# A causal mask carried in the idle contraction rows of the decay matmuls, with two reorderings elsewhere

## The edit

The gates stage now builds, on GpSimd, two 128x128 bf16 patterns, and spreads each over the 16 heads of `aml` and `amr`, which now have 128 rows and two copies (the second by DMA). The decay matmul then contracts over 128 rows: 6 as before and 122 that hold the causal mask. The causal matmul is gone. The last columns of a chunk, which the 122 rows do not reach, are set to zero by VectorE after the multiplication (`clear`), with a small dummy instruction ahead of it, and the matmul with the values waits for that. The queries of the first two batches stay where attention reads them, so their copies by DMA fall away. In the gates VectorE evaluates the polynomial of log(1+e) before it waits for ScalarE's logarithm, and one activation table is loaded ahead. In the last step of the mixture the output products of the expert before stand behind the first third of the last expert's hidden products, with ScalarE's, VectorE's and GpSimd's parts moved to fit; and an output product waits for the third of the hidden rows that it reads rather than for all three.

```diff
+    c.eng.wait_ge(*log_ready)
     c.link(nc.vector.copy_predicated(log_u, mask.bitcast(U32), poly))
...
-            dve.wait_ge(e_ready, 2)
-            log1p_exp(nc, c, e[:, :, :], lu[:, :, :], poly[:, :, :], mask[:, :, :])
+            dve.wait_ge(e_ready, 1)
+            log1p_exp(nc, c, e[:, :, :], lu[:, :, :], poly[:, :, :], mask[:, :, :], (e_ready, 2))
...
             nc.scalar.activation(g.tanh[:, :], g.branch[:, :], ACT.Tanh).then_inc(tanh_ready, 1)
+            nc.scalar.preload_act_table_set("natural_log_exp_and_others")
...
-            nc.gpsimd.memset(g.aml[:, :, :], 1.0)
-            nc.gpsimd.memset(g.amr[:, :, :], 1.0)
+            c = Chain(pool, pool_chain)
+            for rows, outs, steps in ((maskl, g.aml, ((ALU.not_equal, MASKED, -5, 1, [[-1, P]], 0),
+                                                      (ALU.is_ge, MASKED, P - 2, -1, [[0, P - SPARE - 1]], SPARE + 1))),
+                                      (maskr, g.amr, ((ALU.is_gt, 1.0, 6, -1, [[1, P]], 0),))):
+                c.link(nc.gpsimd.memset(rows[:, :], 0.0))
+                for compare, fill, base, sign, pattern, lo in steps + ((ALU.is_ge, 1.0, -6, 1, [[0, P]], 0),):
+                    c.link(nc.gpsimd.affine_select(out=rows[:, lo:P], in_=rows[:, lo:P], compare_op=compare, fill=fill,
+                                                   base=base, pattern=pattern, channel_multiplier=sign))
+                nc.gpsimd.tensor_copy(outs[0][:, :, :], rows[:, :].rearrange("p (o t) -> p o t", o=1).broadcast_to(
+                    [P, NH, P])).then_inc(masks_ready, 1)
...
+            for k, rows in enumerate((g.aml, g.amr)):
+                sp.wait_ge(masks_ready, k + 1)
+                sp.dma_start(rows[1][:, :, :], rows[0][:, :, :]).then_inc(masks_kept, 16)
...
-                sp.dma_start(qst[u][:, :, :], g.qT_all[:, bass.ds(b * DC, DC), :]).then_inc(q_in[u], 16)
+                if b < 2:
+                    sp.sem_inc(q_in[u], 16)
+                else:
+                    sp.dma_start(qst[u][:, :, :], g.qT_all[:, bass.ds((b - 2) * DC, DC), :]).then_inc(q_in[u], 16)
...
-                    nc.tensor.matmul(out[:, gg * P:(gg + 1) * P], aml[32 * c:32 * c + 6, h, :], amr[32 * c:32 * c + 6, h, :],
-                                     start=(gg == 0), stop=(gg == 3), skip_group_check=True)
-                nc.tensor.matmul(out[:, :], g.identb[:, :], g.causal[:, :, :].rearrange("p a t -> p (a t)"), start=False,
-                                 stop=True, skip_group_check=True).then_inc(filled, 1)
+                    last = nc.tensor.matmul(out[:, gg * P:(gg + 1) * P], aml[c][:, h, :], amr[c][:, h, :], start=True, stop=True)
+                last.then_inc(filled, 1)
...
                 pe.wait_ge(v_ready, 2 * b + c + 1)
+                pe.wait_ge(cleared, 4 * i + r + 1)
...
+            def clear(i, r):
+
+                c, lo = r % 2, P - 32
+                dve.wait_ge(c_done, 16 * i + 4 * r + 4)
+                nc.vector.tensor_tensor(g.none[:, 0:1], g.none[:, 1:2], g.none[:, 2:3], ALU.mult)
+                wide = lambda t: t[lo:P, :].rearrange("p (o t) -> p o t", o=1).broadcast_to([32, NH, P - SPARE])
+                nc.vector.copy_predicated(dec[c][lo:P, :, :, SPARE:P].rearrange("p k g t -> p (k g) t"),
+                                          wide(g.corner).bitcast(U32), wide(g.zeros)).then_inc(cleared, 1)
...
                 for k in range(4):
                     weigh(i, r, k, decay_use(i, r, k))
+                clear(i, r)
                 if r >= 1:
                     take(i, r - 1)
...
-                    pe.wait_ge(hl_ready, 3 * u.q + 3)
                     pe.wait_ge(wh2, 2 * u.wset + 2)
...
+                    if j == 0:
+                        pe.wait_ge(hl_ready, 3 * u.q + k + 1)
...
+                    if m == 0 and soon:
+                        for j in range(2):
+                            back(before, j)
...
+                if soon:
+                    if not after:
+                        split2(u)
+                    for j in range(2):
+                        stage(before, j)
...
+                    if s == 2 and soon:
+                        give(k - 1, 0)
+                        give(k - 1, 1)
```

More of the change, by code:

```diff
@@ L30 @@
 MASKED = -1e30
+SPARE = P - 6
 SMALL_E = 0.01
@@ L101, in _ @@
                                            base=0, pattern=[[-1, P]], channel_multiplier=1))
[L102 to L106, removed]
+            c.link(nc.gpsimd.memset(g.none[:, :], 0.0))
+            c.link(nc.gpsimd.memset(g.zeros[:, :], 0.0))
+            c.link(nc.gpsimd.memset(g.corner[:, :], 0.0))
+            c.link(nc.gpsimd.affine_select(out=g.corner[:, :], in_=g.corner[:, :], compare_op=ALU.is_ge,
+                                           fill=1.0, base=SPARE, pattern=[[1, P - SPARE]], channel_multiplier=-1))
             c.link(nc.gpsimd.memset(g.before[:, :], 1.0))
@@ L323, in copy @@
                     nc.scalar.activation(xT[k][:, :, :], psT[k][:, :, :], ACT.Copy).then_inc(xt_ready, 1)
-                    nc.scalar.activation(g.qT_all[:, bass.ds(n * DC, DC), :], psT[k][:, :, :],
-                                         ACT.Copy).then_inc(emptied, 1)
+                    to = g.qst[k][:, :, :] if r == 0 else g.qT_all[:, bass.ds((n - 2) * DC, DC), :]
+                    nc.scalar.activation(to, psT[k][:, :, :], ACT.Copy).then_inc(emptied, 1)
             def sums(i, r):
@@ L355, in _, with log1p_exp @@
             run(act, step, keep)
-def log1p_exp(nc, c, e, log_u, poly, mask):
+def log1p_exp(nc, c, e, log_u, poly, mask, log_ready):
     nc.vector.tensor_scalar(mask, e, SMALL_E, None, ALU.is_lt)
@@ L383, in gate_stage @@
         parts = a.sb("gparts", [P, 2, 2, 3, S], BF16)
+        maskl, maskr = [a.sb("gmask" + n, [P, P], BF16) for n in "lr"]
+        pool_chain, masks_ready, masks_kept = map(a.sem, ("gt_pool", "gt_masks_ready", "gt_masks_kept"))
         psE = [a.ps(f"gpsE{k}", [P, 3, P]) for k in range(2)]
@@ L477, in _ @@
             sp.wait_ge(saved, 96)
+            sp.wait_ge(masks_kept, 32)
 def attention_stage(nc, g, d):
@@ L484, in attention_stage @@
         kT = [a.sb(f"kT{u}", [P, DC, S]) for u in range(2)]
-        qst = [a.sb(f"qst{u}", [P, DC, S]) for u in range(2)]
+        qst = g.qst
         ctxs = [a.sb(f"ctxs{u}", [P, 2, D]) for u in range(2)]
@@ L503, in attention_stage @@
         (filled, emptied, v_ready, qk_done, c_done, inter_done, back_done, sq_ready, o_taken, red_done, ve_ready,
-         x_done, t_ready, kk_ready, qsc_ready, state_zero, weights_set, y_ready, state_done, state_taken, chain, pch, ach) = map(
+         x_done, t_ready, kk_ready, qsc_ready, state_zero, weights_set, y_ready, state_done, state_taken, cleared, chain, pch, ach) = map(
             a.sem, ["at_" + n for n in (
@@ L507, in attention_stage @@
                 "red_done", "ve_ready", "x_done", "t_ready", "kk_ready", "qsc_ready", "state_zero", "weights_set", "y_ready", "state_done",
-                "state_taken", "chain",
+                "state_taken", "cleared", "chain",
                 "pool", "act")])
@@ L567, in load_decay @@
             def load_decay(b, c):
-                lo = 32 * c
-                sp.dma_start(aml[lo + 3:lo + 6, :, :], d.am[0][:, bass.ds(b, 1), :, c * P:(c + 1) * P].rearrange(
+                sp.dma_start(aml[c][3:6, :, :], d.am[0][:, bass.ds(b, 1), :, c * P:(c + 1) * P].rearrange(
                     "q b h t -> q (b h) t")).then_inc(am_in[c], 16)
-                sp.dma_start(amr[lo:lo + 3, :, :], d.am[1][:, bass.ds(b, 1), :, c * P:(c + 1) * P].rearrange(
+                sp.dma_start(amr[c][0:3, :, :], d.am[1][:, bass.ds(b, 1), :, c * P:(c + 1) * P].rearrange(
                     "q b h t -> q (b h) t")).then_inc(am_in[c], 16)
@@ L784, in weigh @@
                 dk = dec[c][:, k, :, :].rearrange("p a t -> p (a t)")
-                nc.vector.scalar_tensor_tensor(out=dk, in0=psQ[:, k, :], scalar=SCALE, in1=dk,
-                                               op0=ALU.mult, op1=ALU.mult).then_inc(c_done, 1)
+                weighed = nc.vector.scalar_tensor_tensor(out=dk, in0=psQ[:, k, :], scalar=SCALE, in1=dk, op0=ALU.mult, op1=ALU.mult)
+                weighed.then_inc(c_done, 1)
+            def clear(i, r):
[5 more added lines that the diff above has]
+                                          wide(g.corner).bitcast(U32), wide(g.zeros)).then_inc(cleared, 1)
             def take(i, r):
@@ L1080, in walk @@
                     list(step(expert(i, r - 1), expert(i, r), expert(i, r + 1)))
-            list(step(expert(LOOPS, R0 - 1), expert(LOOPS, R0), None))
+            list(step(expert(LOOPS, R0 - 1), expert(LOOPS, R0), None, True))
         @block.sync
@@ L1203, in back, with step @@
                 last.then_inc(y_done, 1)
-            def step(before, u, after):
+            def step(before, u, after, soon=False):
                 for m in range(FC):
@@ L1212, in step @@
                     yield
+                    if m == 0 and soon:
```

(40 more changed lines are left out.)

## The program it belongs to

```python
log_f = log_sigmoid(fg); F = cumsum(log_f)            # fg, ig: gates, 16 heads
log_D = where(tril, F_t - F_s, -inf) + ig_s           # s <= t only
D = exp(log_D - max_s(log_D))
C = (q @ k.T) / sqrt(32) * D
h = C / (maximum(abs(C.sum(-1)), exp(-max)) + 1e-6) @ v   # then a norm per head, ln_scale
# mixture: 16 experts, top 2 of each token, 256 rows per expert, and one shared expert
h = silu(rows @ W1.T) * (rows @ W3.T)                 # 352 hidden columns
out[token] += weight * (h @ W2.T)
```

## Where the time went without the edit

| what | value |
|---|---|
| time, median of 3 runs (lowest to highest) | 823.45 us (821.46 to 826.2) |
| the profiled execution: its own time, its span | 822.99 us, 821.2 us |
| TensorE busy | 720.1 us (88%) |
| VectorE busy | 503.7 us (61%) |
| ScalarE busy | 418.2 us (51%) |
| GpSimd busy | 387.2 us (47%) |
| matmuls of L614 (the causal mask), busy | 51.8 us in 128 |

### One profiled run, no edit

The page is one execution under the profiler, slowest core; times in us unless marked ns, Lnnn a source line. Parts: engine busy times, 40 slices in busy tenths (PEclk is TensorE's granted clock), DMA queues, the critical chain, the costliest instruction groups (busy, mean ns, idle before and its releaser), DMA issues.

```text
span 821.2 us, 20216 instructions
## 1 busy us (share of the span) xinstructions
PE 720.1 (88%) x7408; PEld 607.1 (74%) x7408; DVE 503.7 (61%) x992; ACT 418.2 (51%) x849; POOL 387.2 (47%) x587
## 2 busy tenths in 40 slices
PE   0874089999999998299999999999999999999993
PEld 0542057677767766178889999899999999999992
DVE  4772726667676766786525979443465767676740
ACT  0765336666666665443436323222456666666651
POOL 3111145778777776332211254214236575757553
PEclk9998559999999999599999999999999999999997
DMA  7882183545353530448772321332468888888854
GB/s 257 275 276 88 45 248 109 145 132 163 117 174 109 171 105 3 156 154 306 247 249 102 103 98 57 93 101 68 160 229 213 259 217 256 218 254 220 253 122 51
DMA packets 90720, 135.57 MB, mean 165 GB/s; under 512 B 16720, under 2 KB 44112, under 8 KB 90672
## 3 DMA queue, kind: packets, MB, share of 16 engines
q1 hardware_dynamic: 74128, 107.41, 39.8%
q0 software_dynamic: 7168, 17.04, 10.4%
q10 hardware_dynamic: 9376, 10.49, 3.9%
HBM read 92.32 MB, written 34.21 MB: 154 GB/s over the span
## 4 chain that ended last, share of the span: by engine, by line
PE 52%; DVE 3%; DMA 2%; POOL 1%; ACT 1%; issue 0%; SPq 0%; POOLq 0%; ACTq 0%
PE psH L1184 31%; PE psY L1201 15%; PE psT L1164 2%; PE psR L1225 2%; DMA xT<-over13l 1%; PE psT L1233 1%; DVE xnorm L1591 1%; DMA out<-ystage,sidx 1%; DVE xl L1414 1%; DVE stats L1482 1%; POOL out L1680 1%; PE psG L1240 1%; DVE over13h L1591 1%; ACT over13l L1362 0%; DVE over2l L1582 0%
## 5 line engine op out<-in xcount | busy, mean ns | idle before, releaser
L1184 PE MATMUL psH<-xh,w13h 128*128 128x256 f32 (+1 forms) x768 | 222.7, 290 | 3.0 <-DVE w13l L1426 3.0
L1184 PE MATMUL psH<-xh,w13l 128*128 128x256 f32 (+1 forms) x768 | 216.6, 282 | 0.0
L1184 PE MATMUL psH<-xl,w13h 128*128 128x256 f32 (+1 forms) x768 | 216.0, 281 | 0.0
L1648 POOL TENSOR_TENSOR hl<-sg,hh 128x256 fp32r<-128x256 f32 (+1 forms) x96 | 78.5, 823 | 212.8 <-ACT hh L1299 212.3
L1184 PEld LDWEIGHTS psH<-xh,w13h 128*128 128x128 f32 (+1 forms) x768 | 138.6, 180 | 12.2 <-issue 7.6
L1184 PEld LDWEIGHTS psH<-xl,w13h 128*128 128x128 f32 (+1 forms) x768 | 138.9, 181 | 0.7
L1184 PEld LDWEIGHTS psH<-xh,w13l 128*128 128x128 f32 (+1 forms) x768 | 138.8, 181 | 0.0
L1294 ACT ACTIVATE sg<-psH 128x256 f32<-128x256 f32 (+1 forms) x96 | 36.4, 379 | 132.4 <-PE psH L1184 131.5
L1420 DVE TENSOR_TENSOR sg<-sg,psH 128x256 f32<-128x256 f32 (+1 forms) x96 | 40.0, 417 | 99.7 <-ACT sg L1294 99.7
L709 ACT ACTIVATE dec<-ring 128x512 f32<-128x512 f32 x128 | 76.2, 595 | 44.9 <-PE ring L614 41.8
L785 DVE SCALAR_TENSOR_TENSOR dec<-psQ,dec 128x512 f32<-128x512 f32 x128 | 79.7, 682 | 11.9 <-PE psQ L626 10.1
(11 more groups left out here) (221 smaller groups left out, 1417.1 us busy)
## 6 DMA issues: line engine op xcount, KB each, us to landing
raw<-w13T SPq DMA_DIRECT2D x64, 352.0 KB, 4.3
gcT<-ctxT ACTq DMA_DIRECT2D x8, 1024.0 KB, 5.8
kT<-ctxT SPq DMA_DIRECT2D x16, 512.0 KB, 5.4
qst<-qT_all SPq DMA_DIRECT2D x16, 512.0 KB, 6.3
ctxs<-ctx SPq DMA_DIRECT2D x16, 512.0 KB, 3.5
xn<-xnorm SPq DMA_DIRECT2D x16, 512.0 KB, 3.7
out<-xres SPq DMA_DIRECT2D x16, 512.0 KB, 4.9
raw<-w2T SPq DMA_DIRECT2D x16, 512.0 KB
```

Of the source, the lines that this page charges most:

```text
L1184: last = nc.tensor.matmul(psH[m][0:n, v, :], w[wp][:, c, col:col + n], x[xp][:, c, :], start=(c == 0 and k == 0), stop=(c == DC - 1 and k ...
L1648: nc.gpsimd.tensor_tensor(hs[u.p][1][0:n, m, :], sg[0:n, m, :], hs[u.p][0][0:n, m, :].bitcast(F32), ALU.subtract).then_inc(hl_ready, 1)
```

## Timing with the edit

The kernel now needs 2.9% less time.

The time fell from 824.4 us to 800.47 us (medians of 4 runs each); the ratio is 0.9713, with a 95% interval of 0.9676 to 0.9751. The profiled execution after has a span of 799.6 us against 821.2 us.

What follows compares the result with a forecast made beforehand. It took TensorE as attention's limit, then VectorE (5.3 us) and GpSimd (5.6 us) as bounds. Steps 22, first steps 2, gates 1.5, end 3, queries 0.5 make 29 us, less 2 for waits: 796 us, range 786 to 808.

Steps and rivals of the forecast that it cites:

- TensorE was the limit and the matmul was on its path: Attention: TensorE busy 14.53 of 15 us; four causal matmuls per step, removed, are 0.9 to 1.3 us.
- The decay matmuls on 128 rows would cost what they cost on 6: Attention: decay matmuls keep their 128 columns and should cost the same on 128 rows as on 6.
- The new step of 5.95 us: Attention, per chunk: steps fall from 6.65 to about 5.95 us, 0.7 us less over 32 steps, 22 us.
- The clear would cost VectorE 0.4 us per chunk: Attention: one dummy and one small masked copy add 0.4 us per chunk, taking VectorE from 4.9 to 5.3 us per step.
- 2 us were held back for new waits between VectorE and GpSimd: Whole kernel: 2 us taken off the 29 us sum for new waits between VectorE and GpSimd.
- The first steps would give 2 us more: Start of attention, where the clock is at half: 2 us of gain beyond the 22 us of the steps.
- the queries kept in place 0.5 us: Queries of two batches kept in place: a gain of 0.5 us at most.
- The gates would give 1.5 us unless GpSimd's masks held VectorE up: Gates: mask no longer waits for the logarithm (VectorE idle 2.64 us); 1.5 us gained if GpSimd's mask building does not delay VectorE.
- The end would give 3 us: Last mixture step: an earlier scatter lands before TensorE ends, last scatter issued at about 810 instead of 813.26; 3 us.

## Review

### Why the prediction was right in its direction and size, and where its terms were off

The main cause of the gain is the causal matmul taken out of attention's 128 decay tiles. With it put back and all else of the change kept but its masks and its clear, attention took 229.3 us and the kernel 816.73 us; with it out, 210.8 us and 800.47 us. The time forecast, 796 us in a range of 786 to 808 us, was 4.5 us low.

**TensorE was the limit and the matmul was on its path: right.** Per two chunks TensorE's busy time was 12.85 us before (117.84 of 122 us, of 13.30) and 10.58 us after (105.30 of 122, of 12.26): 2.3 us less for eight matmuls, 0.28 us each, as the timeline of the kernel before had said (0.23 to 0.32 us).

**The decay matmuls on 128 rows would cost what they cost on 6: right.** Their mean went from 222 to 226 ns, their weight loads from 95 to 100 ns. The Trainium skill's page "TensorE: Matmul & The Clock Gate", in its section on LDWEIGHTS, has the load's time go by its columns and not by its rows. The trace agrees to 5 ns.

**The new step of 5.95 us: too short, and this is the term that failed.** The step became 6.13 us, so the 30 steps of the steady part gave 15.1 us where 0.7 us each is 21 us. The forecast took the bound from the other engines' sums of work: VectorE at 5.3 us, GpSimd at 5.6 us. What set the step were hand-overs, in which one engine waits until another has filled or emptied a buffer. Of the 2.3 us freed per two chunks 1.2 us came back as idle time of TensorE, which waits in turn for ScalarE: ScalarE empties two banks and also copies the output tile and the states. TensorE's wait for ScalarE was 0.34 us per two chunks before and 1.51 us after; with the causal matmul put back it was 0.34 us again, so that matmul had covered the waits. Two more runs tell ScalarE from VectorE. With the exponentials of half the heads left out, each 0.21 us shorter, the waits for ScalarE fell by 0.45 us and two chunks by 0.28 us. With the clear taken from VectorE, 18.8 us of its work in 122 us, two chunks fell by 0.06 us and attention by 1.1 us. Even so 1.06 us of the waits for ScalarE remained, which no run with the matmul out took away. A third bank has no place: `psQ` takes four, the ring two and `psO` two. The Trainium skill's page "PSUM — Partial Sum Buffer", in its section on the matmul accumulator, counts eight banks, and these tiles fill them.

**The clear would cost VectorE 0.4 us per chunk: off.** It measured 0.46 us alone, and 1.02 us on average (0.45 and 0.57 us), since GpSimd's scaling of the queries holds it up: that ran from 186.00 to 187.27 us, and VectorE's one-element instruction, begun at 186.37, ended at 187.29. The Trainium skill's page "SBUF — State Buffer", in "SBUF: two separate sides", describes a port pair that a VectorE instruction with two inputs in SBUF and a GpSimd instruction that reads SBUF lock for a whole instruction; these rows agree, and the weighing (VectorE's multiplication of `dec` with `psQ`), which takes one input from PSUM, runs beside GpSimd's products at its usual 0.62 us. Little of it reaches the path: in one chunk of four VectorE reads the sums in `psO` late, TensorE waits 0.30 us for that, and the chunk takes 5.92 us, where it takes 5.80 us without the clear.

**2 us were held back for new waits between VectorE and GpSimd: the wrong pair of engines.** These waits exist, as the clear shows, but with the whole clear left out attention fell by 1.1 us only. The new waits that count are TensorE's for ScalarE, and the forecast had no term for them.

**The first steps would give 2 us more, the queries kept in place 0.5 us: both too low.** From the first queries' matmul to the third, 15.99 us became 11.83 us: 4.2 us, where the sum had 3.4 us (0.7 us for each of two steps, and the 2 us). TensorE's granted clock is 0.50 at the start of the stage and rises to 1.00 within these steps; its mean in 102.2 to 125 us was 0.54 before and 0.69 after. With the matmul put back this stretch took 15.06 us, so 0.9 us of the 4.2 us is not the matmul's: it lies in the second chunk (8.88 us against 9.83 us), in which the clock rose earlier than before. The first queries came 4.33 us after the stage's first load instead of 5.87 us, and 4.49 us with the matmul put back.

**Luck.** The steady steps fell 5.9 us short of the sum. The first steps and the first queries gave 1.8 us more than it had, and the 2 us held back for other waits happened to cover a part of the rest. So the time came nearer than the step did.

**The gates would give 1.5 us unless GpSimd's masks held VectorE up: they did.** They gave 0.7 us. The copy of the second mask pattern ran until 85.70 us, and the polynomial's first instruction, 0.43 us long before, took 1.69 us, until 85.99 us. With the masks gone and the reordering kept, the gates gave 1.9 us.

**The end would give 3 us: it gave 2.4.** From the start of the last expert's first hidden matmul to the last scatter's issue, 23.08 us (from 790.18) became 20.68 us (from 770.80). The scatters of the expert before did come early, and the last copy no longer waits for them. But GpSimd issues them ahead of its products for the second third of the hidden rows, and TensorE stood idle 1.67 us for those. Single executions differ by nearly as much: with the same instructions this stretch took 19.98 to 21.16 us in the four other runs, and the whole mixture took 485.6 us here and 483.6 us in the run with the matmul put back.

### What to carry to other kernels

When work is taken off a busy engine, the new step need not be the next engine's sum of work: ask which hand-overs the removed work was covering, and price the waits that they become. Here they took back 1.2 of the 2.3 us that were freed per two chunks. A busy share of 0.91 does not make an engine the limit; take its work away and see whether the step moves, or whether the engine merely waits for as long. And when single executions are compared by the length of a stage, look first at where the clock rose: here that alone moved attention by up to 1.7 us.

### What the runs showed that was not expected

A one-element instruction of VectorE took 0.92 us where 0.16 us is its own time, and a copy of 32x96 elements 1.35 us for 0.30 us, when GpSimd's scaling of the queries, a product of 128x512 elements, had started before them. GpSimd's own product of 128x16 elements takes 0.65 us where VectorE's addition to the residual is running as it starts, and 0.22 us else.

With the exponentials halved and the clear left out together, attention took 207.45 us, longer than the 204.95 us with the exponentials halved alone. Of the 2.5 us, 1.6 us lie in the first two chunks, where the clock rose a chunk later; why it did stays open, as the first two queries' matmuls had begun at the same times in both, to 0.01 us. The other 0.9 us are the steady steps, in which the next chunk's queries wait 0.19 or 0.32 us for VectorE's weighing; why less work makes that end later stays open too.
